# First feed-forward product by one level of Strassen in three of four passes

### What is the reference?

```python
xn = layernorm(x)                                  # [16, 2048, 1024]
q = xn @ q_w.T + q_b
xd = conv1d(xn, stride 2, depthwise, 3 taps) + conv_b
k, v = xd @ k_w.T + k_b, xd @ v_w.T + v_b          # 1024 keys, 16 heads of 64
s = softmax(q k^T / 8) v @ out_w.T + out_b
h = gelu(einsum('nd,edh->neh', xn, w1) + b1)       # E = 8, H = 2048
y = einsum('neh,ehd->ned', h, w2) + b2
ffn = (y * norm_g[:, None, None]).sum(axis=1)      # norm_g: one number per token
out = x + s * silu(ffn)
```

### What was edited?

In passes 1 to 3 (chunks from `PG = 16` on) the first product of a chunk is made in four quads `j`. A quad covers hidden blocks `j` and `j + 4` and all 1024 tokens, as a 2 by 2 block product over halves of hidden units, features and tokens, in Strassen's seven products of 4 matmuls each; 28 products, 112 matmuls, where there were 128. The three last products of a quad are accumulated in PSUM onto earlier ones; VectorE makes the rest of the sums in six operations (`quad`), and ScalarE copies the first product out and applies four GELUs. The sums of token blocks are made once per pass (`token_combo`). The five sums of weight blocks per quad are made by VectorE in pass 0 (`combos`), stored to DRAM as bf16, and loaded again in passes 1 to 3; two raw weight blocks per quad are loaded as before, with a cast. Weights now sit in 16 slots of one product each. For the space, keys and values no longer stay in SBUF: they are written to DRAM and loaded by head pair. Some steps of the jobs are moved (denominators from group 10 to 12, the split earlier), and the output projections and final steps at the start of a pass lie among the products.

```diff
+PG = 16
+CI = {0: 0, 2: 1, 3: 2, 5: 3, 6: 4}
+OGN = [9, 11, 13, 15, 17, 19, 21, 23]
...
-        kf = sb("kf", [128, 8, 1024], BF16)
-        vp = sb("vp", [128, 8, 1024], BF16)
+        kpr = sb("kpr", [128, 2, 1024], BF16)
+        vpr = sb("vpr", [128, 2, 8, 128], BF16)
+        SB = sb("SB", [128, 5, 4, 512], BF16)
+        t1 = sb("t1", [128, 512], F32)
+        T2 = sb("T2", [128, 512], F32)
...
+        WR = W1.rearrange("p u c m -> p (u c) m")
+        WS = [WR[:, 4 * s:4 * s + 4, :] for s in range(16)]
+        T1 = [t1[:, :], xntm.bitcast(F32)[:, :]]
...
 # TensorE
-                for i in range(16):
+                for i in range(16 if gc < PG else 0):
...
+                if gc >= PG:
+                    r0 = RG[gc, 0]
+                    xh = xn[half]
+                    b11, b22 = xh[:, 0:4, 0:512], xh[:, 4:8, 512:1024]
+                    rhs = [b22, SB[:, 0], SB[:, 1], SB[:, 2], SB[:, 3], b11, SB[:, 4]]
+                    dst = [A[0], A[1], B[r0 % 2], B[(r0 + 1) % 2], A[0], A[1], B[r0 % 2]]
...
+                    for k in range(28):
+                        j, m = k // 7, k % 7
+                        P = pno(gc, k)
+                        e.wait_ge((s_wr if m in CI else s_ws)[P % 16], 16 * NLOAD[P])
...
+                        if m in (2, 3):
+                            if j > 0:
+                                e.wait_ge(s_dv, dno(gc, j - 1) + 3 + m)
+                            else:
+                                ring_free(r0 + m - 2)
+                        if m == 4:
+                            e.wait_ge(s_p5, dno(gc, j) // 6 + 1)
+                        if m > 4:
+                            e.wait_ge(s_dv, dno(gc, j) + m - 4)
+                        for kk in range(4):
+                            mm = e.matmul(dst[m], WS[P % 16][:, kk, :], rhs[m][:, kk, :],
+                                          start=(kk == 0 and m < 4), stop=(kk == 3),
+                                          skip_group_check=(m > 3))
+                        mm.then_inc(s_pr, 1)
...
+                        if c == 0 and k in OGN:
+                            o_group(p - 1, 1, OGN.index(k))
...
                     if i == 0:
-                        e.wait_ge(s_h, 16 * gc + 15)
+                        e.wait_ge(s_h, 16 * gc + (15 if gc < PG else 12))
+                        if gc >= PG:
+                            e.wait_ge(s_dv, dno(gc, 3) + 5)
...
-                    for u in range(8):
+                    for u in range(8) if gc < PG else (0, 1, 2, 4, 5, 6, 7, 3):
+                        if i == 0 and gc >= PG and u in (7, 3):
+                            e.wait_ge(s_h, 16 * gc + (14 if u == 7 else 15))
...
 # ScalarE
+                if gc >= PG:
+                    def gelu(src, u, ts):
+                        e.activation(out=h[:, u, ts * 512:(ts + 1) * 512], in_=src, func=AF.Gelu,
+                                     bias=b1[:, uh * 8 + u, e_i:e_i + 1]).then_inc(s_h, 1)
+
+                    def gelu_rest(j):
+                        e.wait_ge(s_dv, dno(gc, j) + 5)
+                        gelu(T1[j % 2], j, 0)
+                        e.wait_ge(s_dv, dno(gc, j) + 6)
+                        gelu(T2[:, :], j + 4, 1)
...
+                    for j in range(4):
+                        e.wait_ge(s_pr, pno(gc, 7 * j) + 1)
...
+                        e.activation(out=T1[j % 2], in_=A[0], func=AF.Identity).then_inc(s_p5, 1)
...
+                        if j > 0:
+                            gelu_rest(j - 1)
...
+                        e.wait_ge(s_dv, dno(gc, j) + 3)
+                        gelu(A[0], j, 1)
...
+                        e.wait_ge(s_dv, dno(gc, j) + 4)
+                        gelu(A[1], j + 4, 0)
...
+                    gelu_rest(3)
...
 # VectorE
+            def combos(gc, j):
+                lo, hi = W1[:, j, 0:4, :], W1[:, j, 4:8, :]
+                lo2, hi2 = W1[:, j + 4, 0:4, :], W1[:, j + 4, 4:8, :]
...
+                for i, (x0, x1, op) in enumerate([(lo, hi, ALU.add), (lo, hi2, ALU.add),
+                                                  (lo2, lo, ALU.subtract), (lo2, hi2, ALU.add),
+                                                  (hi, hi2, ALU.subtract)]):
+                    e.tensor_tensor(out=STG[j][:, 512 * i:512 * i + 512].rearrange("p (a b) -> p a b", b=128),
+                                    in0=x0, in1=x1, op=op).then_inc(s_cmb, 1)
...
+            def quad(gc, j, hook):
+                D0, r0 = dno(gc, j), RG[gc, 0]
+                a, b_, c_, d_ = A[0], A[1], B[r0 % 2], B[(r0 + 1) % 2]
+                t = T1[j % 2]
+                e.wait_ge(s_p5, D0 // 6 + 1)
+                e.wait_ge(s_pr, pno(gc, 7 * j + 1) + 1)
+                e.tensor_tensor(out=t, in0=b_, in1=t, op=ALU.subtract).then_inc(s_dv, 1)
+                hook(4 * j)
+                e.wait_ge(s_pr, pno(gc, 7 * j + 2) + 1)
+                e.wait_ge(s_dv, D0 + 1)
+                e.wait_ge(s_h, 16 * gc + 4 * j)
+                e.tensor_tensor(out=T2[:, :], in0=c_, in1=t, op=ALU.add).then_inc(s_dv, 1)
+                hook(4 * j + 1)
+                e.wait_ge(s_pr, pno(gc, 7 * j + 4) + 1)
+                e.wait_ge(s_dv, D0 + 2)
+                e.tensor_tensor(out=T2[:, :], in0=a, in1=T2[:, :], op=ALU.add).then_inc(s_dv, 1)
+                e.wait_ge(s_pr, pno(gc, 7 * j + 5) + 1)
+                e.wait_ge(s_dv, D0 + 3)
+                e.tensor_tensor(out=T2[:, :], in0=T2[:, :], in1=b_, op=ALU.subtract).then_inc(s_dv, 1)
+                hook(4 * j + 2)
+                e.wait_ge(s_pr, pno(gc, 7 * j + 6) + 1)
+                e.tensor_tensor(out=t, in0=c_, in1=t, op=ALU.add).then_inc(s_dv, 1)
+                e.wait_ge(s_dv, D0 + 4)
+                e.tensor_tensor(out=T2[:, :], in0=d_, in1=T2[:, :], op=ALU.add).then_inc(s_dv, 1)
+                hook(4 * j + 3)
...
-                if c == 0 and p > 0:
-                    for t in range(8):
-                        final((p - 1) * 16 + 8 + t)
...
+                    if c == 0 and i in (5, 6, 7, 8, 9, 10, 12, 13):
+                        final((p - 1) * 16 + 8 + (5, 6, 7, 8, 9, 10, 12, 13).index(i))
...
+                    if c == 15 and p + 1 < NPASS and i < 10:
...
+                        token_combo(p + 1, i)
```

More of the change, by code:

```diff
@@ L76, with pno, load_table, dno @@
 RG, RD, RUSER = ring_table()
+PG = 16
+CI = {0: 0, 2: 1, 3: 2, 5: 3, 6: 4}
+KVN = [7 * j + d for j in range(4) for d in (1, 3, 5, 6)]
+OGN = [9, 11, 13, 15, 17, 19, 21, 23]
+def pno(gc, k):
+    return (gc - PG) * 28 + k
+def load_table():
+    cnt, tab = {}, []
+    for P in range((NGC - PG) * 28):
+        key = (P % 16, (P % 28) % 7 in CI)
+        cnt[key] = cnt.get(key, 0) + 1
+        tab.append(cnt[key])
+    return tab
+NLOAD = load_table()
+def dno(gc, j):
+    return ((gc - PG) * 4 + j) * 6
 LNB = {1: 8, 2: 12, 17: 16, 18: 20, 33: 24, 34: 28}
@@ L206, in build_program @@
         s_l1 = sem("s_l1")
+        s_pr = sem("s_pr")
+        s_p5 = sem("s_p5")
+        s_dv = sem("s_dv")
+        s_sb = sem("s_sb")
+        s_cmb = sem("s_cmb")
+        s_wst = sems("s_wst", 4)
+        s_wr = sems("s_wr", 16)
+        s_ws = sems("s_ws", 16)
+        s_kst = sems("s_kst", 4)
+        s_vst = sems("s_vst", 4)
+        s_kl = sems("s_kl", 2)
+        s_vl = sems("s_vl", 2)
         s_h = sem("s_h")
@@ L268, in _, with combo_load @@
+            def combo_load(gc, k):
+                j, m = k // 7, k % 7
+                if m in CI:
+                    P = pno(gc, k)
+                    e.dma_start(out=WS[P % 16],
+                                in_=d_wc[gc % NCHK, j, :, CI[m] * 512:CI[m] * 512 + 512]
+                                .rearrange("p (a b) -> p a b", b=128)).then_inc(s_wr[P % 16], 16)
             for gc in range(NGC):
                 p, c = gc // NCHK, gc % NCHK
+                b = p // 2
+                kv_l1 = p % 2 == 0 and c == 1
+                kv_l2 = p % 2 == 0 and c == 3
+                if gc < PG:
+                    for j in range(4):
+                        combo_store(gc, j)
+                        if kv_l1:
+                            kv_store(b, 0, j)
+                    if kv_l1:
+                        for i in range(4, 16):
+                            kv_store(b, 0, i)
+                else:
+                    for k in range(28):
+                        if k + 16 < 28 or gc + 1 < NGC:
+                            if (k + 16) % 7 in CI and k + 16 < 28 or (k - 12) % 7 in CI and k >= 12:
+                                e.wait_ge(s_pr, pno(gc, k) + 1)
+                                if k + 16 < 28:
+                                    combo_load(gc, k + 16)
+                                else:
+                                    combo_load(gc + 1, k - 12)
+                        if kv_l1 and k in KVN:
+                            kv_store(b, 0, KVN.index(k))
+                        if c == 0 and k - 4 in OGN:
+                            f = (p - 1) * 16 + 8 + OGN.index(k - 4)
+                            final(f)
```

(60 more changed lines are left out.)

175 lines of the change are left out of this document (140 added, 35 removed).

### What did one profiled run look like?

The page is one execution under the profiler, slowest core; times in us unless marked ns, Lnnn a source line. Parts: engine busy times, 40 slices in busy tenths (PEclk is TensorE's granted clock), DMA queues, the critical chain, the costliest instruction groups (busy, mean ns, idle before and its releaser), DMA issues.

```text
span 4359.0 us, 59984 instructions; the slowest of 8 cores (4346.4 to 4359.0 us)
## 1 busy us (share of the span) xinstructions
PE 4268.0 (98%) x20754; PEld 1827.2 (42%) x20754; DVE 1657.9 (38%) x2200; ACT 1608.9 (37%) x2152; POOL 456.3 (10%) x868
## 2 busy tenths in 40 slices
PE   7999999999999999999999999999999999999998
PEld 3444444444444444444444434344444444444443
DVE  4343443332534423323444353532435323323334
ACT  2324444333244433333322244443333333333332
POOL 2110101001011011011011101011010110011010
PEclk9999999999999999999999999999999999999999
DMA  9554444445654344344485434344345443344343
GB/s 174 89 89 60 71 60 72 67 63 81 129 97 88 62 71 71 61 71 73 93 155 99 84 58 73 56 66 76 65 87 127 65 77 66 63 71 75 63 71 97
DMA packets 146478, 352.71 MB, mean 81 GB/s; under 512 B 17416, under 2 KB 17544, under 8 KB 144656
## 3 DMA queue, kind: packets, MB, share of 16 engines
q0 software_dynamic: 121856, 297.92, 42.9%
q1 hardware_dynamic: 23472, 50.87, 3.7%
q10 hardware_dynamic: 864, 0.09, 0.0%
HBM read 629.90 MB, written 16.78 MB: 148 GB/s over the span
## 4 chain that ended last, share of the span: by engine, by line
PE 88%; issue 5%; DVE 4%; DMA 2%; DVEq 0%; POOL 0%; ACT 0%; SPq 0%; POOLq 0%; ACTq 0%
PE pA L482 39%; PE pB L594 35%; PE pA L526 3%; PE pV L558 3%; PE pS L542 2%; DVE acc L891 2%; DMA ows<-ow 1%; PE pS L452 1%; PE pA L542 1%; PE pV L452 1%; DVE y L945 1%; PE pB L576 1%; DVE hl L898 1%; PE pS L422 1%; PE pS L428 1%
## 5 line engine op out<-in xcount | busy, mean ns | idle before, releaser
L594 PE MATMUL pB<-W,h 128*128 128x512 bf16 x8192 | 1854.0, 379 | 3.5 <-DVE y L941 2.2
L482 PE MATMUL pA<-xn,W 128*128 128x512 bf16 x8192 | 1798.7, 379 | 3.6 <-ACT xn L654 2.9
L945 DVE TENSOR_TENSOR y<-pB,y 128x512 f32<-128x512 f32 x960 | 658.2, 689 | 2250.0 <-PE pB L594 2249.5
L688 ACT ACTIVATE h<-pA,b1s 128x512 bf16<-128x512 f32 x1024 | 705.7, 689 | 1462.9 <-PE pA L482 1462.9
L594 PEld LDWEIGHTS pB<-W,h 128*128 128x128 bf16 x8192 | 769.9, 98 | 1034.9 <-issue 166.3
L482 PEld LDWEIGHTS pA<-xn,W 128*128 128x128 bf16 x8192 | 782.1, 98 | 944.1 <-issue 16.6
L891 DVE TENSOR_TENSOR acc<-acc,X 128x1024 f32<-128x1024 f32 x384 | 468.7, 1221 | 20.6 <-DVE acc L891 0.9
L730 ACT ACTIVATE X<-pS 128x1024 bf16<-128x1024 f32 x256 | 261.9, 1023 | 556.0 <-PE pS L544 535.4
L293 POOL DMA_DIRECT2D W<-w x512 | 271.5, 530 | 1560.7 <-PE pA L482 1519.4
L299 POOL DMA_DIRECT2D W<-w x256 | 135.3, 533 | 2132.9 <-PE pB L594 2132.5
L730 ACT ACTIVATE X<-pA 128x1024 bf16<-128x1024 f32 x256 | 261.1, 1020 | 0.0
(11 more groups left out here) (116 smaller groups left out, 1573.7 us busy)
## 6 DMA issues: line engine op xcount, KB each, us to landing
W<-w POOLq DMA_DIRECT2D x512, 256.0 KB, 4.2
W<-w POOLq DMA_DIRECT2D x256, 512.0 KB, 7.1
xt<-x SPq DMA_DIRECT2D x64, 256.0 KB, 4.0
out<-og SPq DMA_DIRECT2D x64, 256.0 KB, 2.7
xt<-x SPq DMA_DIRECT2D x24, 512.0 KB, 4.7
qws<-qw POOLq DMA_DIRECT2D x32, 256.0 KB, 4.3
ows<-ow POOLq DMA_DIRECT2D x7, 1024.0 KB, 11.5
y<-x SPq DMA_DIRECT2D x8, 512.0 KB, 11.4
```

The lines of the kernel that those rows point to most:

```text
L482: mm = e.matmul(A[i % 2], W1[:, u, cc, :], xn[half][:, cc, ts * 512:(ts + 1) * 512], start=(cc == 0), stop=(cc == 7))
L594: mm = e.matmul(B[r % 2], h[:, u, t * 128:(t + 1) * 128], W2[:, dh, u, :], start=(u == 0), stop=(u == 7))
L688: e.activation(out=h[:, u, ts * 512:(ts + 1) * 512], in_=A[i % 2], func=AF.Gelu, bias=b1[:, uh * 8 + u, e_i:e_i + 1]).then_inc(s_h, 1)
L945: e.tensor_tensor(out=y[:, dh, t, :], in0=B[RG[gc, i] % 2], in1=y[:, dh, t, :], op=ALU.add).then_inc(s_y, 1)
```

### How fast was the old version?

| what | value |
|---|---|
| time, median of 3 | 4364.98 us |
| profiled execution: time / span of its slowest core | 4360.94 us / 4359.0 us |
| TensorE busy | 4268.0 us, 98% of the span, 20754 matmuls |
| VectorE / ScalarE busy | 1657.9 us (38%) / 1608.9 us (37%) |
| granted TensorE clock, the 8 cores | 0.997 to 0.999 |
| chain that ended last | TensorE 88%; the first product's line 39%, the second's 35% |
| DMA in 100 us of a middle pass (3000 to 3100) | 45% of the 16 engines, 74 GB/s |

### What was predicted before the run?

The prediction took TensorE to bound the kernel. From 4365 us it took 166 us for matmuls removed and gave back 78 us for new dependences: 4277 us, 8 times in 10 between 4230 and 4340 us.

### What happened to the run time?

Slower: a run takes 1.0% more time than it did.

| | before | after |
|---|---|---|
| time, median | 4364.98 us | 4423.22 us |
| ratio, with its 95% interval | | 1.0101 (1.0073 to 1.0129) |
| core 7 of the profiled execution, span | 4359.0 us | 4390.9 us |
| core 7, TensorE busy | 4268.0 us (98%) | 4151.9 us (95%) |
| core 7, VectorE busy | 1657.9 us (38%) | 2556.0 us (58%) |

The change made the kernel slower by about 1%. In some executions of every kernel, the one before too, a die of four cores is granted less clock for long and the time is over 1.5% longer; these are left out everywhere.

The account below looks back on a forecast made before the run.

Parts of the forecast that it names:

- each matmul for 0.216 us: First product: sixteen matmuls fewer in each of 48 chunks remove 768 x 0.216 = 166 us, all on the chain.
- the wait at the end of the first product: Two VectorE operations, last GELU, table load and query copy delay the scores: 1.2 us in some 30 chunks, 36 us.
- chunks without jobs: In the 9 chunks without jobs the second product waits 1.05 us for its bank: 10 us.
- the one for the seams: At pass changes VectorE has the final steps and token sums beside the quads: 15 us.
- the weight sums of pass 0: 20 operations of at most 0.69 us a chunk fit into VectorE's idle first product: 5 us.
- the added bytes fit: Added bytes fit beside the traffic of before; key and value loads have a whole job's lead; no cost set.
- The quads' boundary: Product 4's bank passes VectorE and ScalarE, about 1.8 us against 1.73 us: 0.08 us a quad, 12 us.
- The other way it named: Each quad boundary stalls about a microsecond, VectorE, ScalarE and weight slots forming one ring with TensorE: 4500 us; slower given 0.06.

### Why was the prediction wrong?

The prediction was 4277 us (4230 to 4340), faster by 2%. The medians are 4423.22 against 4364.98 us; over all executions that count the change is slower by 1.0% (0.7 to 1.3%). An execution without the stretch in which two cores had a granted clock of 0.81 took 4392.94 us: slower by 0.6%.

**The main cause.** TensorE made 768 matmuls fewer, worth 165.7 us. It lost these, and 31.9 us more, in waits and in matmuls at the lower clock behind them: 197.6 us on core 7, which had no stretch at 0.81 in either profile. Of these, 99.5 us are in pass 0 and six chunks of passes 1 to 3 at the seams (those with keys, values or output projections in them), and 96.1 us in the other 42 chunks of those passes, the ordinary ones, 2.3 us in each. Three edits of the changed kernel show the reasons. Mending the order of transfers and of VectorE's work at the seams took 45.5 us away; a second pair of PSUM banks for the quads 19.5 us; and ScalarE's copy of the queries ahead of its table load 29.9 us. All three together took 94.1 us, and the kernel became faster than the one before (4301.93 us in one execution, against about 4364 us). So the cause is not one wait: the old order had slack in many places, and the new work uses it up. Some 100 us of the 197.6 us are left after the three edits and only described by the traces.

**What the prediction had right.** It took each matmul for 0.216 us, and all of them as on the chain: with two sets of banks the first product of an ordinary chunk was shorter by 3.45 us, exactly sixteen matmuls. It saw the wait at the end of the first product (two VectorE operations, last GELU, table load, query copy) as the trace shows it, and set 1.2 us in some 30 chunks; the scores waited 29.2 us in 27 chunks, mostly 1.10 us. Of chunks without jobs it said that the second product waits 1.05 us for its bank, which seven did.

**The step that failed most** is the one for the seams. It set 15 us for the pass changes, where VectorE has the final steps and the token sums beside the quads, and 5 us for the weight sums of pass 0, the only term there. Measured were 76.9 and 22.6 us: 20 us were set where 99.5 us were lost. Three things were missing from it:

- The order of a queue. SyncE issued the token loads of the layer norm behind stores that wait for the last value; the load came late, VectorE waited 9.9 us and TensorE 9.7 us. This was so too with the first product of before put back (4396.27 us), and with two token loads ahead of the stores it was gone. The prediction looked at bytes ("the added bytes fit"), not at what stands ahead of what. In the start of chunk 1 of pass 0 the bytes didn't fit either: with a DMA share of 1.01 the key weights landed after 17.7 to 21.7 us instead of 6.4 to 9.1 us, and TensorE waited 8.3 us. Which of the added transfers delays them isn't shown.
- Work that had lived in VectorE's idle time. The convolution of pass 2, 18 us, ran beside a first product in which VectorE had nothing to do; behind the quads it held TensorE for 17.10 us. Spread among them it cost 9.5 us there and gave 17.9 us back.
- The clock. On core 7 it was granted at its lower level 13 times, each time at a wait of 2.0 to 17.1 us, and matmuls then came 0.42 us apart. An estimate from their distances: about 25 us for all falls together, against 7 us in the kernel before.

**The quads' boundary** is the second step that failed. The PSUM bank of a quad's product 4 is read by a VectorE and then by a ScalarE operation before the next quad may write it. That way was set at 0.08 us over the time in which it can hide, at three boundaries a chunk, 12 us. It is 0.22 to 0.23 us, at all four: VectorE starts 0.34 us after the next product begins and not 0.26 us, and TensorE resumes 0.14 us after the GELU. Over 192 quads that is 44 us. A chain of about the length of the time it has to hide in should be given its error as a cost, times the number of its turns. Not seen at all was that VectorE still has the sums of the last job to make when a first quad begins: behind chunks with two jobs TensorE waited nine times 1.0 to 1.1 us for that, 9.6 us.

**The weight sums** themselves took 6.8 us a chunk for 20 operations, 0.34 us apart, where the bound was 0.69 us each; they held nothing up, and the 22.6 us of pass 0 are mostly waits for transfers. The Trainium skill, "VectorE: DVE Perf Modes", section "The perf-mode tier table (the rule you actually need)", lets a tensor-tensor operation on bf16 in SBUF run at twice the pace of one in fp32. The trace is near it: 0.34 us apart and 0.42 us long for 128x512 in bf16, 0.61 us apart and 0.69 us long in fp32 with one operand in PSUM.

**The other way it named**, a stall of about a microsecond at each quad (4500 us), didn't happen; the time ended slower by many smaller waits.

### What carries over to other kernels?

When a change removes work from an engine that was busy 98% of the time, the gain is bounded by the slack of every hand-over around it. List, stretch by stretch, what ran in the idle time of the engine that gets the new work, and what stands behind the new stores in each queue. Do this first for the stages that aren't the steady one; here pass 0 and six chunks at the seams lost as much as the 42 ordinary ones. A dependence that crosses three engines and has to fit into two groups of matmuls needs a second set of banks, not an exact fit (25.9 us instead of 26.8 us here). And a copy that releases the bounding engine goes ahead of a table load (33.8 us instead of 35.0 us).

### What did the runs show that was not expected?

- The gains of the three edits nearly add up: 45.5, 19.5 and 29.9 us alone by the spans of single executions and 94.1 us together; 80.3 and 91.0 us by the times. In the ordinary chunks the two edits together gave more (60 us) than the sum of each alone (24 and 29 us), since an earlier end of the first product had only made the wait for the query copy longer.
- A long wait of TensorE shows twice. Behind 17.10 us of idle time eight matmuls took 3.36 us instead of 1.73 us, and on core 7 the changed kernel's clock fell to its lower level 13 times, each at one of its long waits; the kernel before had three such falls, one at the start and two where it waited for output weights.
- In one execution two cores of eight were granted 0.81 of the clock for about 150 us of their first 257 us, in another of the same program none. That cost the slowest core about 25 us, over a quarter of what the three edits gave back, and whether any of it is the change's own cost is open. Each core's clock has to be read before a difference of this size is given a cause.
